# Products of constants at two places of TensorE's order: an earlier start of the first seven, and four new ones in a gap of the self attention

## The diff under test

The first edit takes away TensorE's wait for `in_x` at the head of its program, so that its first piece waits for the constants alone; the first use of the tokens on VectorE still waits for `in_x`. The second issues four products ahead of the wait for the normed tokens, for tile B's norm 7 alone, into a PSUM bank that no result lives in at that time. Their operand is the region `ones`, which by then holds other data of finished stages; their result is never read.

```diff
+FILL = (0, 4)
+
...
         def norm_pe(pe, n, t):
+            if n == 7:
+                for _ in range(FILL[t]):
+                    pe.matmul(side[t][1][:, 0:P], ones, ones, start=True, stop=True)
             pe.wait_ge(xn_ready[t], n + 1)
             if n == 2:
                 pe.wait_ge(consts_ready, 5)
...
         @block.tensor
         def _(pe):
-            pe.wait_ge(in_x, 16)
-
             def all_pe(name):
```

## The program it belongs to

```python
x = x + _L0_xattn_ref(_layernorm(x), ctx, mask, W, b)        # one head
x = x + _L0_ffn_ref(_layernorm(x), ...)                      # 8 experts, the best one per token
x = x + _L1_xattn_ref(_layernorm(x), ctx, ctx, ...)          # 16 heads
x = x + _L1_ffn_ref(_layernorm(x), ...)                      # 8 experts of 512, the best two, then a norm
x = x + _L2_xattn_ref(_layernorm(x), ctx, ctx, ...)          # one head
x = x + _L2_ffn_ref(_layernorm(x), ...)                      # low rank, gelu
x = x + _L3_xattn_ref(ctx, _layernorm(x), ...)               # 8 heads, keys of context and tokens
x = x + _L3_ffn_ref(_layernorm(x), ...)                      # self attention of 16 heads, then 8 experts
```

```python
def _L3_ffn_ref(x, ...):
    hn = _layernorm(x, ln1_g, ln1_b)
    q, k, v = heads(hn @ wq + bq), heads(hn @ wk + bk), heads(hn @ wv + bv)
    scores = jnp.einsum('bhqd,bhkd->bhqk', q, k) / jnp.sqrt(jnp.float32(D))
    o = jnp.einsum('bhqk,bhkd->bhqd', softmax(scores), v)
    x = x + (o @ wo + bo)
    ...                                   # norm, gate, argmax, relu experts
```

## The kernel as it stood

| what | value |
|---|---|
| time, median of 3 runs | 185.01 us (184.77 to 185.41) |
| profiled execution: its own time | 185.11 us |
| its span, slowest core (cores from 180.3 us) | 183.2 us |
| PE busy | 162.0 us, 88% |
| PE weight loads busy | 143.4 us, 78% |
| DVE / ACT / POOL busy | 105.5 / 107.4 / 29.2 us |
| mean granted TensorE clock, by core | 0.980 to 1.000 |
| HBM read | 15.07 MB |

### Profiler output for the unedited kernel

One profiled execution on the slowest core, in us unless ns is written; L12 is line 12 of the kernel. 1 busy time (PEld: TensorE's weight loads), 2 busy tenths in 40 slices (PEclk: granted clock), 3 DMA queues, 4 the chain that ended last, 5 costly groups with the idle time before them and its releaser, 6 DMA issues.

```text
span 183.2 us, 3785 instructions; the slowest of 8 cores (180.3 to 183.2 us)
## 1 busy us (share of the span) xinstructions
PE 162.0 (88%) x1380; PEld 143.4 (78%) x1380; DVE 105.5 (58%) x345; ACT 107.4 (59%) x333; POOL 29.2 (16%) x72
## 2 busy tenths in 40 slices
PE   0998897899889999999788799999779699999994
PEld 0977775678669999999675689788464579999994
DVE  0557498598798456122778745566798864221222
ACT  3065336686698636757645537683286956767570
POOL 1601003012335031000223110013211122000000
PEclk9999999999999999999999999999975999999999
DMA  5999999979920000000000000000000000000000
GB/s 144 256 235 253 285 342 345 353 268 330 390 100 4 0 2 4 0 0 4 0 0 5 0 0 0 5 0 2 4 0 0 0 4 0 4 2 0 0 4 29
DMA packets 2754, 15.44 MB, mean 84 GB/s; under 512 B 432, under 2 KB 1200, under 8 KB 1840
## 3 DMA queue, kind: packets, MB, share of 16 engines
q1 hardware_dynamic: 2592, 15.01, 25.6%
q10 hardware_dynamic: 144, 0.20, 0.3%
HBM read 15.07 MB, written 0.13 MB: 83 GB/s over the span
## 4 chain that ended last, share of the span: by engine, by line
PE 72%; DVE 10%; DMA 8%; ACT 4%; issue 2%; SPq 1%; POOL 1%; DVEq 0%
PE psum L496 17%; PE psum L482 16%; DMA l_w<-in_l 8%; PE psum L901 3%; PE psum L1188 3%; PE psum L1394 2%; PE psum L1210 2%; PE psum L1237 2%; PE psum L733 2%; PE psum L889 2%; PE psum L723 2%; PE psum L1403 1%; PE psum L895 1%; DVE small L568 1%; PE psum L266 1%
## 5 line engine op out<-in xcount | busy, mean ns | idle before, releaser
L555 ACT ACTIVATE ebuf<-psum,small 128x128 f32<-128x128 f32 x144 | 40.4, 380 | 15.8 <-PE psum L482 15.8
L496 PE MATMUL psum<-f_w,ebuf 128*128 128x128 f32 x288 | 37.9, 276 | 0.9 <-ACT cwT L541 0.9
L482 PE MATMUL psum<-xnT,f_w 128*128 128x128 f32 x288 | 37.4, 277 | 0.0
L496 PEld LDWEIGHTS psum<-f_w,ebuf 128*128 128x128 f32 x288 | 34.8, 192 | 1.5 <-issue 1.5
L482 PEld LDWEIGHTS psum<-xnT,f_w 128*128 128x128 f32 x288 | 34.6, 192 | 0.3 <-issue 0.2
L568 DVE SCALAR_TENSOR_TENSOR small<-psum,cw,small 128x128 f32<-128x128 f32 x32 | 11.0, 350 | 14.7 <-PE psum L496 14.0
L252 POOL TENSOR_TENSOR rstd<-ve,mhalf 128x1 f32<-128x1 f32 x18 | 9.9, 549 | 59.8 <-DVE ve L238 48.5
L568 DVE SCALAR_TENSOR_TENSOR moe<-psum,cw,moe 128x128 f32<-128x128 f32 x16 | 5.4, 350 | 9.7 <-PE psum L496 9.5
L396 PE MATMUL psum<-once 128*128 128x128 f32 x34 | 6.3, 341 | 4.7 <-DMA small<-in_small 4.7
L396 PEld LDWEIGHTS psum<-once 128*128 128x128 f32 x34 | 5.6, 249 | 4.7 <-DMA small<-in_small 4.7
L266 PE MATMUL psum<-small,xn 128*128 128x128 f32 x14 | 4.0, 295 | 5.6 <-DVE xn L247 5.6
(11 more groups left out here) (232 smaller groups left out, 325.3 us busy)
## 6 DMA issues: line engine op xcount, KB each, us to landing
f_w<-in_f SPq DMA_DIRECT2D x4, 2048.0 KB, 35.4
l_w<-in_l SPq DMA_DIRECT2D x4, 512.0 KB, 13.9
small<-in_small SPq DMA_DIRECT2D x1, 1458.5 KB, 19.9
f_w<-in_f SPq DMA_DIRECT2D x1, 1024.0 KB, 10.1
l_w<-in_l SPq DMA_DIRECT2D x1, 1024.0 KB, 22.7
rows<-in_rows SPq DMA_DIRECT2D x1, 320.0 KB, 15.6
small<-in_small SPq DMA_DIRECT2D x1, 216.0 KB, 4.7
small<-in_small ACTq DMA_DIRECT2D x1, 192.0 KB, 3.9
```

Of the source, the lines that this page charges most:

```text
L482: ins = pe.matmul(s.hidden(k), s.w1(k // M.fc, k % M.fc), tok(xnT, s.t), start=True, stop=True)
L496: ins = pe.matmul(s.y_at(e), s.h_at(e, c), s.w2(e, c), start=(c == 0), stop=(c == M.fc - 1))
L555: act.activation(s.h_at(k // M.fc, k % M.fc), s.hidden(k), M.func, bias=W(M.b1)[:, k:k + 1]).then_inc(hT_ready[t], 1)
```

## Timing with the edit

The change made the kernel slower. Over ten executions of each, the median went from 185.05 us (183.78 to 185.41) to 187.44 us (185.67 to 189.23).

The account below looks back on a forecast made before the run. Taken to bound: the slowest of eight cores, with the layer 1 value weights' load limiting core 3's start and clock dips costing 1.9 us. Sum: 185.0 - 1.9 (clock held) + 0.6 (dip kept) = 183.7 us, range 182.5 to 185.1.

Parts of the forecast that it names:

- the early start: Kernel start: TensorE's seven products of ones run from about 1.1 us; worth nothing on core 3, perhaps 1 to 1.5 us elsewhere.
- fit into that gap and delay nothing: Self attention: four products of ones, 1.06 us, fit the 1.79 us TensorE stands ahead of the second tile's transpose.
- hold the clock: Self attention: the four products were expected to hold the clock on most cores; core 3 gives back 1.9 us at best.
- A mean clock of 0.98: Whole span, cores 3 and 6: about 7.3 us at 1.2 instead of 2.4 GHz, costing about 1.9 us against core 0.
- Slowest of eight: Whole kernel: the slowest of eight cores keeps part of a clock dip, perhaps 0.6 us.
- The strongest way to the other side: Products do not hold the clock, moved phases let one core fall twice, 0.7 us more: 185.7 us; chance of slower 0.08.
- the sum: Whole kernel: 185.0 - 1.9 + 0.6 = 183.7 us.

## Review

### Why the prediction was wrong

The prediction was 183.7 us, faster, in a range of 182.5 to 185.1 us; the kernel became 0.9% slower (ratio 1.0094; medians 187.44 against 185.05 us). Two separate causes make the loss, each shown by a run of its own: with the four products alone the kernel took 185.69 against 185.09 us (ratio 1.0036, 1.0006 to 1.0065), with the early start alone 186.20 us (1.0046, 1.0008 to 1.0084). Added up that is 1.0082, inside the interval of the change (1.005 to 1.0138).

**The four products "fit into that gap and delay nothing": they stand somewhere else.** The prediction took the transpose with 1.79 us of idle time ahead of it, at 133.33 us, for tile B's norm 7. Both tiles' transposes come from one source line. Tile B's is the earlier one, at 127.41 us, inside dense work; the one with the gap is tile A's. Core 3 of the kernel before:

```profile
126.91 0.66 PE L1216 MATMUL psum<-small,ebuf 128*128 128x128 f32 x4
127.41 0.27 PE L266 MATMUL psum<-small,xn 128*128 128x128 f32 x1
127.61 0.44 PE L1210 MATMUL psum<-pT,f_w 77*64 77x128 f32 x4
```

In the changed kernel the products run back to back with the work around them, 0.89 us from their first start to the transpose, and the gap is still 1.79 us. So they lay on the path of every core; with them alone the mean core span rose from 181.64 to 182.58 us. Nor did they hold the clock from there: between 132 and 144 us it was low on four of the eight profiled cores of the changed kernel, against five before. The description of the kernel before, which puts tile B's norm 7 directly behind tile A's scores, has the tiles the wrong way round. Moved ahead of tile A's norm 7, the same products delayed nothing (185.08 us).

**The early start, taken to be worth nothing on a core bound by the weights' load and 1 to 1.5 us elsewhere: it was not harmless.** The expert products of the first block began 2.3 us earlier (13.35 instead of 15.63 us), as forecast. The value weights of layer 1 came no earlier (12.0 to 15.2 us from issue to landing, against 12.1 to 15.1 us before), so what was gained in front turned into waiting: 2.97 to 3.44 us on three cores, where the kernel before had at most 1.01 us. On cores that kept their clock the gain was small as well: those at 1.000 through the whole span ended 0.45 us earlier in the median (180.35 instead of 180.80 us). Behind such a wait TensorE mostly ran at 1.2 GHz. Over eight traces of these kernels, 12 of 15 cores that waited 1.9 us or more had the low clock right after, and none of 49 with shorter waits. The work behind it is dense, so it is paid: between two cores of the changed kernel, one that kept its clock and one with 0.74, 0.50 and 0.91 from 16 to 28 us, the difference from the weights to tile A's norm 7 (at 133.69 and 137.33 us) was 2.25 us.

That this is the cause of the second loss is shown by filling the wait. Eight products of the identity ahead of it, on which no result hangs, took the early start from a ratio of 1.0046 to 0.9985 (0.9955 to 1.0016), and the whole change from 1.0111 (1.0071 to 1.0150) to 1.0046 (1.0014 to 1.0078): twice about 0.6%. In the change they left the mean core span as it was (182.51 against 182.56 us) and brought the mean of the slowest core from 185.17 down to 183.80 us. With the wait filled, the early start neither loses nor gains anything that these runs resolve. On all but one of those sixteen profiled cores the clock stayed at 1.00 from 12 to 28 us; on that one the value weights came at 20.01 us and 2.88 us of waiting were left.

The Trainium skill, "TensorE: Matmul & The Clock Gate", section "HAM oscillation — how this bites in real kernels", describes this pattern: bursts of products with waits for DMAs between them, and the next burst starting cold. The traces here agree, with 1.05 us for six records at full clock and 1.91 us after a wait of 3.34 us.

**A mean clock of 0.98, priced at about 1.9 us: mis-sized, because of where it was low.** The 1.9 us was the difference of two whole spans, core 3 and core 0. Core 3 came to tile A's norm 7 1.08 us later, with its clock still at 1.000, having waited for its weights. Between that transpose and the next, core 3 took 13.64 us and core 0 12.77 us, so 1.08 of the 1.9 us was arrival and 0.87 us was the clock. A third core, at 0.82 and 0.75 from 130 to 138 us, took 12.76 us there: the low clock cost it nothing, since in this stage TensorE waits for ScalarE and VectorE (VectorE was busy 7.8 of those 8 us). The run with the products in the true gap agrees: in its profile the clock was 1.00 on all eight cores from 128 to 144 us, and the time did not move (1.0013, 0.9983 to 1.0043). A low clock costs time only as far as TensorE sets the pace of the stage behind it: 0 to 0.87 us there, and about 1.5 us in the last experts, where one pair of cores shows it (37.8 against 36.3 us to the end).

**Slowest of eight.** The prediction treated an early gain on some cores as a gain of the kernel. With the early start alone the mean core span fell by 0.2 us (181.64 to 181.42), and the slowest core's mean rose by 0.7 us (183.17 to 183.88). The time is the maximum; a change that makes most cores faster and one core in some executions much slower is a loss. This also widens the runs: 184.15 to 188.04 us with the early start alone, 183.67 to 186.94 us before.

**The strongest way to the other side** was drawn as one core whose clock falls twice in the moved phases, at 185.7 us. That the loss would come from more falls on the slowest core was right, but the falls that cost the second loss stand at the wait for the value weights of layer 1, and the sum had no term for them, nor for four products that delay everything behind them.

What stays open: why the value weights land between 15.6 and 20.0 us on different cores and executions, and why waits of 1.91, 2.17 and 2.65 us left the clock alone while one of 1.90 us did not. The Trainium skill, "TensorE: Matmul & The Clock Gate", section "Part 1: The HAM clock gate", says of the rise of the clock at the start of a kernel that its point varies from run to run, with the phase in which the first products meet the monitor. Mixed outcomes at the falls would fit a phase of that kind, but no run here varied the phase alone.

### What to carry to other kernels

Before counting on idle time ahead of an instruction, prove which instruction it is: where a helper gives both tiles' instructions one line, follow the neighbours of that tile. Speeding up what stands ahead of a load that sets the time only lengthens the wait for it, and on TensorE a longer wait can cost the clock for the dense work behind it; if the front is made faster, fill that wait. Price a low clock from the stage in which it lies, between two marks on two cores, and judge a kernel on many cores by its slowest core, not by its mean.

### What the runs showed of the hardware

In the first 28 us of the kernel the granted clock fell at or right behind single waits of 1.90 to 4.24 us for a load on 12 of 15 cores, and on none of 49 cores whose longest wait there was shorter. In the self attention it fell behind a gap of only 1.79 us followed by sparse work, on five of eight cores of the kernel before, and on none of the eight cores profiled when the gap was cut to 0.71 us by 1.16 us of products whose results nobody reads.

The first seven products of ones were slow although the granted clock of those stretches says 1.00: 14 records took 3.25 us at the start of core 1 of the changed kernel (0.23 us each), while eight took 1.06 us later (0.13 us each). If a lower clock is the reason, the granted clock of the rows does not show it there.
